# Retention and expert kernel: the front reordered, the odd sums in another bank, and W1's first half between the values and the state product

**Profiler page.** How to read it: one execution, slowest core, us unless ns; L and a number is a source line. 1 busy time by engine, 2 the same in 40 slices (tenths; PEclk the granted TensorE clock), 3 DMA queues, 4 the chain that set the end, 5 groups by cost and what they waited for, 6 DMA issues and landing times.

```text
span 680.7 us, 32960 instructions
## 1 busy us (share of the span) xinstructions
PE 613.3 (90%) x14236; PEld 499.0 (73%) x14236; DVE 476.4 (70%) x1522; ACT 414.3 (61%) x841; POOL 431.4 (63%) x420
## 2 busy tenths in 40 slices
PE   3678889997999998998998998999999999999755
PEld 3556678885777777886886887887887887878633
DVE  5879868897111116887887887887887888887641
ACT  2455757777424233876776776777677777777322
POOL 4662487876001116888788888887887887786530
PEclk9699999999999999999999999999999999999966
DMA  9930011002225220000000000000000000000001
GB/s 274 372 117 4 11 34 31 26 24 61 94 77 147 77 72 21 13 12 11 11 12 12 12 11 15 12 8 8 8 7 8 8 8 24 24 23 23 18 17 31
DMA packets 27200, 30.21 MB, mean 44 GB/s; under 512 B 3112, under 2 KB 21808, under 8 KB 26800
## 3 DMA queue, kind: packets, MB, share of 16 engines
q1 hardware_dynamic: 23696, 21.28, 10.0%
q0 software_dynamic: 3072, 6.82, 3.3%
q10 hardware_dynamic: 288, 0.01, 0.0%
HBM read 18.65 MB, written 9.45 MB: 41 GB/s over the span
## 4 chain that ended last, share of the span: by engine, by line
PE 40%; POOL 9%; issue 7%; DVE 4%; ACT 1%; POOLq 0%; DMA 0%; DVEq 0%; ACTq 0%
PE bank L417 21%; PE bank L412 6%; POOL rstd L1105 5%; PE bank L518 4%; PE bank L537 3%; PE bank L527 3%; POOL rs L1105 2%; PE bank L545 2%; POOL rows_now L1146 1%; ACT xhat L713 1%; PE bank L577 1%; DVE rc L833 1%; DVE probs L833 1%; DVE stats L871 1%; DVE rs_ L833 1%
## 5 line engine op out<-in xcount | busy, mean ns | idle before, releaser
L1105 POOL TENSOR_TENSOR rstd<-vare,power 128x16 f32<-128x16 f32 x64 | 186.6, 2917 | 46.4 <-DVE vare L1023 44.2
L417 PE MATMUL bank<-wqkv_all,xT 128*128 128x256 f32 (+1 forms) x512 | 99.2, 337 | 3.3 <-issue 3.3
L713 ACT ACTIVATE xhat<-res,nmr,rs 128x128 f32<-128x128 f32 x224 | 92.0, 485 | 12.9 <-POOL nmr L1123 12.9
L1105 POOL TENSOR_TENSOR rs<-ve,power 128x4 f32<-128x4 f32 x72 | 74.0, 1029 | 39.0 <-DVE ve L880 32.2
L833 DVE TENSOR_TENSOR probs<-bank,cst 128x512 f32<-128x512 f32 x128 | 79.4, 682 | 24.0 <-PE bank L518 23.9
L417 PEld LDWEIGHTS bank<-wqkv_all,xT 128*128 128x128 f32 x512 | 76.3, 195 | 24.3 <-issue 18.8
L1172 POOL TENSOR_TENSOR qk<-rc,rs_ 128x256 f32<-128x256 f32 x100 | 71.1, 731 | 19.3 <-DVE rs_ L833 19.3
L417 PE MATMUL bank<-x2T,w_all 128*128 128x512 f32 x128 | 67.2, 648 | 2.3 <-ACT x2T L779 1.9
L417 PE MATMUL bank<-w_all,hT 128*128 128x128 f32 x512 | 65.6, 284 | 0.8 <-ACT hT L800 0.8
L417 PEld LDWEIGHTS bank<-w_all,hT 128*128 128x128 f32 x512 | 62.9, 200 | 2.3 <-issue 2.3
L412 PE MATMUL bank<-cst,xhat 128*128 128x128 f32 x256 | 40.5, 283 | 21.7 <-ACT xhat L713 9.8
(11 more groups left out here) (108 smaller groups left out, 1276.3 us busy)
## 6 DMA issues: line engine op xcount, KB each, us to landing
e_room<-in_ew SPq DMA_DIRECT2D x16, 256.0 KB, 3.3
slot_x<-e_hT SPq DMA_DIRECT2D x8, 320.5 KB
e_room<-slot_x SPq DMA_DIRECT2D x8, 320.0 KB
slot_y<-e_room POOLq DMA_DIRECT2D x8, 320.0 KB, 4.4
xin<-in_x SPq DMA_DIRECT2D x8, 256.0 KB, 7.3
out<-xin SPq DMA_DIRECT2D x8, 256.0 KB, 2.5
ropec<-in_rope_c SPq DMA_DIRECT2D x2, 512.0 KB, 6.8
ropes<-in_rope_s SPq DMA_DIRECT2D x2, 512.0 KB, 7.9
```

The source lines that it names most:

```text
L417: return pe.matmul(dst, lhsT, rhs, start=start, stop=stop)
L713: last = act.activation(row(dst, j), row(x, j), ACT.Identity, bias=nmr[:, j:j + 1], scale=rs[:, j:j + 1])
L1105: return nc.gpsimd.tensor_tensor(out, v, power[:, 0:v.shape[1]], ALU.pow)
```

**Old kernel.**

| quantity | value |
|---|---|
| median of 3 runs | 687.08 us (687.03 to 687.52) |
| profiled execution's own time, its span | 682.58 us, 680.7 us |
| granted TensorE clock, mean | 0.975 |
| busy: TensorE / its weight loads | 613.3 us (90%) / 499.0 us (73%) |
| busy: VectorE / ScalarE / GpSimd | 476.4 (70%) / 414.3 (61%) / 431.4 us (63%) |
| chain that ended last, by engine | PE 40%, POOL 9%, issue 7%, DVE 4%, ACT 1% |

**Reference program.**

```python
xn = _layernorm(x)                                  # over the last axis
# attn(xn): 4 layers of retention (8 heads of 16) with a GELU network
for i in range(L):
    Yr = _retention(_layer_norm(X, ln_scale, ln_bias), Wq[i], Wk[i], Wv[i], Wg[i], Wo[i], ...) + X
    X = gelu(_layer_norm(Yr, ln_scale, ln_bias) @ W1[i]) @ W2[i] + Yr
# _retention: Q, K rotated; att = (Q K^T) * Dm; Y = att V; Y normed per head; (swish(x Wg) * Y) @ Wo
# ffn(xn): top-1 of 8 experts, capacity N / E * 1.25 + 1
scores = softmax(xf @ wg); top1 = argmax(scores); rank = cumsum(one_hot)[top1] - 1
buf[slot] = xf; y = gelu(buf @ W1[e] + b1) @ W2[e] + b2
out = where(rank < capacity, y[slot], 0) * scores[top1]
return x + attn(xn) + ffn(xn)
```

**Modification.** Five edits. The gate transposes and logits of groups 0 and 1 move behind the projections of step -1 on TensorE, with their copies on ScalarE, and ScalarE forms the normed rows of the next group ahead of them. A one-column Identity at the start of ScalarE's program takes the function table's load. The ranks' product moves in step 2 from ahead of the scores to behind the projections. The odd sums of steps 0 to 2 go to bank 3 in place of bank 1, with bank 3 entered into the table of bank uses. In every step W1's first half comes between the values and the state product; its second half stays behind the state product.

```diff
+        ALWAYS, EARLY, MID, LATE = (range(-1, STEPS + 3), range(-1, 0), range(0, RANKS_AT + 1),
+                                    range(RANKS_AT + 1, STEPS + 3))
+            ("y", 3, 0, y_ready, ALWAYS), ...
+            ("kv1 early", 1, 1, kv_read, EARLY), ("kv1 mid", 3, 1, kv_read, MID), ("kv1", 4, 1, kv_read, LATE),
...
         def odd_sums(t):
-            return "kv1 early" if t in EARLY else "kv1"
+            return "kv1 early" if t in EARLY else "kv1 mid" if t in MID else "kv1"
...
             def gate_rows(t, g):
                 pe.wait_ge(xn_ready, g + 1)
-                if g in (2, 5):
-                    need(pe, y_ready, t)
+                if g == 5:
+                    pe.wait_ge(kv_read, t + 1)
...
             # TensorE's step
-                if t == RANKS_AT:
-                    ranks()
                 if sa:
                     ...
                     scores()
-                if gated:
+                if len(gated) == 3:
                     gate_rows(t, gated[0])
...
                     project(t, 2)
                     project(t, 3)
+                if t == RANKS_AT:
+                    ranks()
                 if len(gated) == 2:
-                    gate_logits(gated[0])
-                    gate_rows(t, gated[1])
+                    gate_rows(t, gated[0])
...
                 if sa:
-                    need(pe, y_ready, n(-1))
+                    free("y", t)
                     ...
                     values(par).then_inc(av_done, 1)
+                if sf:
+                    free("w1a", t)
+                    pe.wait_ge(x2T_ready, n(-2))
+                    mm(place("w1a")[:, :], w1_all[:, layer_of(t - 2), 0:P], x2T[:, :]).then_inc(w1a_psum, 1)
+                if sa:
                     pe.wait_ge(scanned, n(0))
                     earlier().then_inc(inter_done, 1)
...
                 if sf:
-                    free("w1a", t)
-                    pe.wait_ge(x2T_ready, n(-2))
-                    mm(place("w1a")[:, :], w1_all[:, layer_of(t - 2), 0:P], x2T[:, :]).then_inc(w1a_psum, 1)
                     free("w1b", t)
...
                     transposes("tk", lambda j: qk[:, j, P:2 * P], tk_psum)
                     if len(gated) == 2:
-                        gate_logits(gated[1])
+                        gate_logits(gated[0])
+                        gate_rows(t, gated[1])
                     free("kv0", t)
                     ...
                     sums(t, 1).then_inc(kv_psum, 1)
+                    if len(gated) == 2:
+                        gate_logits(gated[1])
...
             # ScalarE
+            act.wait_ge(cleared, 1)
+            act.activation(tanhT[:, 0:1], power[:, 0:1], ACT.Identity)
...
-                    if gated:
+                    if len(gated) == 3:
                         gate_copy(gated[0])
...
-                if gated:
-                    gate_copy(gated[-1])
+                if len(gated) == 3:
+                    gate_copy(gated[2])
...
                     pair_heads(1 - par)
+                    if t == -1:
+                        apply1(t, n)
+                        gate_copy(gated[0])
...
-                if t + 2 < STEPS:
+                if t == -1:
+                    gate_copy(gated[1])
+                elif t + 2 < STEPS:
                     apply1(t, n)
```

More of the change, by code:

```diff
@@ L250, in retention_moe @@
         merged, summed, slot_ready = (sem(n) for n in ("merged", "summed", "slot_ready"))
-        ALWAYS, EARLY, LATE = range(-1, STEPS + 3), range(-1, RANKS_AT + 1), range(RANKS_AT + 1, STEPS + 3)
+        ALWAYS, EARLY, MID, LATE = (range(-1, STEPS + 3), range(-1, 0), range(0, RANKS_AT + 1),
+                                    range(RANKS_AT + 1, STEPS + 3))
         BANK_USES = [
@@ L258, in retention_moe @@
             ("p2", 6, 1, qkv_read[2], ALWAYS), ("p3", 7, 1, qkv_read[3], ALWAYS), ("t2", 0, -2, x2T_ready, ALWAYS),
-            ("w1a", 1, -2, ha_ready, ALWAYS), ("w1b", 5, -2, hb_ready, ALWAYS), ("rt", 7, -1, z1_ready, ALWAYS),
+            ("y", 3, 0, y_ready, ALWAYS), ("w1a", 1, -2, ha_ready, ALWAYS), ("w1b", 5, -2, hb_ready, ALWAYS), ("rt", 7, -1, z1_ready, ALWAYS),
             ("tq", 2, 1, q_ready, ALWAYS), ("tk", 0, 1, kT_ready, ALWAYS), ("kv0", 6, 1, kv_read, ALWAYS),
-            ("kv1 early", 1, 1, kv_read, EARLY), ("kv1", 4, 1, kv_read, LATE),
+            ("kv1 early", 1, 1, kv_read, EARLY), ("kv1 mid", 3, 1, kv_read, MID), ("kv1", 4, 1, kv_read, LATE),
         ]
@@ L488, in experts @@
             def experts():
-                for b in (0, 1, 2, 4, 5, 6, 7):
+                for b in range(8):
                     pe.wait_ge(*last_use(b, 0, EXPERTS_AT))
-                pe.wait_ge(y_ready, EXPERTS_AT)
                 run_experts(expert)
```

**After the run.** New time over old: 1.0108, so slower.

| | kernel before | changed kernel |
|---|---|---|
| median | 686.83 us (8 runs) | 693.82 us (8 runs) |
| range | 684.61 to 688.78 us | 690.04 to 699.0 us |
| profiled execution, its span | 682.58 us, 680.7 us | 698.34 us, 696.5 us |
| granted clock, mean | 0.975 | 0.963 |

The ratio is 1.0108, with a 95% interval of 1.0079 to 1.0136: 7.4 us slower (5.4 to 9.3). I had forecast 683.4 us. The profiled execution of the kernel before is faster than all eight of its timed runs, and that of the changed kernel is among its slowest, so the 15.8 us between their spans is about twice the loss. What follows is read stage by stage, and sizes come from the timed runs. Every ratio here leaves out a run that lies over 1.5% above the fastest of its kernel.

What follows compares the result with a forecast made beforehand. A latency chain through all engines was taken to bound the first 30 us, TensorE's nearly unbroken stream the rest. Front -3.5, form changes +3.8 and hidden stalls -4 gave -3.7 us: 683.4 us, range 679.5 to 688.5.

Steps and rivals of the forecast that it cites:

- The first rotation comes 2.0 us earlier and with it the first scores: Front: table load into the idle start, gate transposes behind the projections; first rotation and first scores about 2 us earlier.
- 1.2 us of the 3.04 us that the variance product waits in step 3 is left as a gain: Step 3: with odd sums in bank 3 the variance product runs early, but the output product needs zT; 1.2 us gained.
- The front's gain passes on to the end: First 30 us and steps 1 to 3: the front's -3.5 us was counted in full in the final time.
- The form changes cost 0.1 to 0.15 us a step, 3.8 us: Steady steps: W1's first half adds one change to the full array and one back, +3.8 us over 30 steps.
- Half of the 8.5 us of stalls in the state product is hidden: State product, 260 to 640 us: 0.9 us of long matmuls hides about half of 8 unexplained TensorE stalls, -4 us.
- The stalls come from 256 short instructions in a row: State product: condition for the -4 us, that its stalls come from 256 short instructions without long matmuls between them.
- The rival of the forecast, 691 us: Steady steps: stalls stay, array-shape changes cost 0.25 us a step, +7.5 against -3.5 us; slower by over 0.2% had 0.21.

**Why the prediction was wrong: the change of array form was priced too low, and its relief was given back.**

The change did two things: it rearranged the first steps, and in every step it put W1's first half, a long product on the full array, between two products that use the array in small tiles. I forecast -3.5 us for the first, +3.8 us for the changes of array form and -4 us for stalls hidden, 683.4 us in all. Measured were 693.82 us against 686.83, ratio 1.0108 (1.0079 to 1.0136), 7.4 us slower. The form changes came to 5.7 us, and neither of the two gains reached the end.

**The main cause is the extra change of TensorE from small tiles to the full array and back in each of 30 steps.** With W1's move alone, on the otherwise unchanged kernel, the time rose by the ratio 1.0116 (1.0059 to 1.0172); with the reordered front alone it stayed, 0.9991 (0.9968 to 1.0014). In steps without a stall the stretch from the values (attention inside a half chunk, small tiles) over the state product (small tiles) and both halves of W1 to the transposes behind them takes 4.20 us instead of 4.01: 0.19 us, over 30 steps 5.7 us. A second such change, with W1's other half inside the state product, added 0.25 us to that stretch. And half of the key and value sums moved between the transposes of queries and keys, which touches neither W1 nor the state product, cost 0.23 us a step and the ratio 1.0093 (1.0057 to 1.0129). The Trainium skill, "TensorEngine Tiling (Array Packing)", section Key Properties, says that changing the tiling mode drains the engine. These traces fit that, with 0.19 to 0.25 us for one pair of changes here, but show only the time and not what the engine does in it.

Point by point:

- *The first rotation comes 2.0 us earlier and with it the first scores.* The cause was right, the size too large. The table load and the gate transposes did leave the path; in the profile of the whole change the projections began 2.03 us earlier (10.48 against 12.51 us) and the rotation 1.79 us (13.50 against 15.29). The first scores gained 1.23 us (27.07 against 28.30), and with the front alone 0.68. The first twelve projection matmuls took 3.55 us instead of 2.94, so tanh of the gate came only 1.21 us earlier, and VectorE stood 0.89 us ahead of the gate where it had stood 0.43.
- *1.2 us of the 3.04 us that the variance product waits in step 3 is left as a gain.* This step failed. The wait went, and with the front alone TensorE was 2.98 us ahead at step 3. But I followed only the wait that was to go and not the one behind it: GpSimd makes the scale of the next norm behind its scatters, which wait for VectorE's slots, and these came 0.42 us earlier. TensorE waited 3.28 us for xhat, the normed rows, instead of 0.98 and kept 0.17 us.
- *The front's gain passes on to the end.* It did not. In step 0 TensorE has waits without a recorded reason, and with the front alone they end at 35.15 and 41.28 us, before at 35.90 and 41.48, so that 0.20 us of the lead was left behind the second. All four end 1.24 to 1.39 us after a packet of instructions has landed. In the profiled run of the whole change step 1 also fell to half the clock: its granted clock from 50 to 55 us is 0.50 (1.2 of 2.4 GHz; 1.00 before), so the twelve projection matmuls took 3.62 us instead of 1.92.
- *The form changes cost 0.1 to 0.15 us a step, 3.8 us.* Mis-sized: 0.19 us, 5.7 us. I took the cost from the state product's 1.15 us ahead of a full-array product against the values' 1.04 ahead of a tiled one. That was no price of a form change: with W1 moved the values stand ahead of a full-array product and still take 1.03 us. The cost lies in W1's halves. Four matmuls in a row start 0.43 us apart; the second of a half behind a tiled product starts 0.53 us after the first, and a tiled product starts 0.53 us after a half's last one, about 0.10 us on either side. By tile size the values (128*32) and the state product (32*32) already differ, so the new order has one change of size more, and the one that it replaced was no cheaper, 1.04 us against 1.03.
- *Half of the 8.5 us of stalls in the state product is hidden.* This step failed. At the state product more than half went: between 265 and 650 us 1.1 us was left, with W1 moved alone as with the whole change. But most of the time came back in other stages. The sum over the 18 steps from 12 to 29, from starts of stages:

```
us, steps 12 to 29     before   W1 alone   whole change
state product           28.88     23.25       23.60
scores                  27.44     28.55       30.56
sums and variance       19.74     22.21       22.51
W1's two halves         32.77     36.31       36.33
all stages             289.31    289.95      293.01
```

The state product gave 5.3 to 5.6 us; scores, sums and variance took back 3.6 us in one profile and 5.9 us in the other; W1's halves took 3.5 us (0.20 us a step) in both. Counted with the shortest step, 15.41 us before and 15.60 with W1 moved, 18 steps leave 11.9 us for stalls and other waits before, 9.2 with W1 moved alone and 12.2 with the whole change.

- *The stalls come from 256 short instructions in a row.* That condition did not hold. Counted along TensorE's 28472 matmuls and weight loads, the waits with no recorded reason stand at the same places in every kernel. The kernel before has them at 11248, 11502, 13763, 14017, 16278 and so on to 26592, the changed one at 11248, 13763, 14016, 16278, 16531 and on: always a multiple of about 251.5 apart, whichever stage has that place. The page counts the packets of the instruction queue (queue and kind: packets, MB, share), the same in all kernels:

```profile
q8 instruction: 113, 1.85, 1.1%
```

That is one packet for each 252 of those instructions. Of all six kernels, 63 such waits of 0.15 us or more lie in steps 8 to 30, and every one ends 1.21 to 1.59 us after such a packet has landed; the other waits of that stretch, which have another place, end anywhere from 0.62 to 4.52 us after one. So these waits go with the loading of TensorE's instructions; no experiment changed the loading itself. With W1's half ahead of them the waits in the state product shrank, at 14017 from 1.41 to 0.20 us and at 16532 from 1.14 to 0.21, but the changed kernel waits 1.31 us at 19547 and 1.49 us at 22062, both in the scores, where the kernel before does not wait.

- *The rival of the forecast, 691 us, with the stalls staying and 0.25 us for each change of form,* came nearest, though not in every part: 0.25 was a little high, and it kept the front's 3.5 us, which were not there. I gave slower 0.21 because the relief at one line looked like time saved.

Open is why TensorE waits at some of these places and not at others. Open too is the part of the 7.4 us beyond 5.7 us. The one profile of W1 alone was of its fastest run (686.40 us) and shows only 0.6 us of loss in the 18 steps above, that of the whole change 3.7 us; so how much of the stall time comes back differs from run to run.

**What to carry to other kernels.**

Where TensorE is the bound, count the changes between full-array and small-tile products as a cost of the order, about 0.2 us for each pair in float32, and put products of one form side by side before filling a gap with one of the other. A stall that disappears at one line counts as gained only when the whole step is shorter: compare the step from start to start, not the line. When a wait is taken out, look for the next one that ends last in the same step; here GpSimd's work behind it ended only 0.2 us earlier, and the rest was waited for. A wait that no row explains is worth counting in instructions: if its places keep one distance whatever the order, look at the loading of instructions.

**What the runs showed of the hardware.**

- An extra pair of changes between full array and small tiles cost much the same wherever it stood: 0.19 us with W1's first half ahead of the state product, 0.25 us with the second half inside it, 0.23 us between two sets of transposes.
- TensorE's waits with no recorded reason keep their places in its instruction stream, multiples of about 251.5 instructions apart in six kernels, and end 1.21 to 1.59 us after a packet of the instruction queue has landed. Their lengths change with the order of the stages: at the state product 8.5 us before, 8.2 us with only the sums moved, 1.1 us with W1 in front of it.
- ScalarE could start later up to a point: with the state product's output 1.05 us later (W1 moved alone) TensorE did not wait for xhat at the end of an undisturbed step, and with another 1.2 us (its other half moved too) it did in nearly every step.
